# Four heads' probabilities transposed by VectorE and transfers, and the weighting with the values regrouped, in a two-layer graph attention kernel

## The chip, the cores and the metric

The program runs on one core of a Trainium2 chip. The time is that of one execution on the device in microseconds (us). Five engines work side by side, each through its own list of instructions: TensorE (PE; its weight loads are listed as PEld), VectorE (DVE), ScalarE (ACT), GpSimd (POOL) and SyncE (SP), which here issues every DMA transfer. They wait for each other by semaphores only.

## The reference

Two layers of pre-norm attention over 32 graphs of 256 nodes with 384 features, 12 heads of 32:

```python
h = jnp.maximum(_layernorm(x, axis=-1), 0.0)
x = x + layer(h, bias, Wq, Wk, Wv, bv, Wo, bo)      # twice; bias is 2 * adj in layer 0, adj in layer 1

q, k = x @ Wq.T, x @ Wk.T                           # split in 12 heads
v = x @ Wv.T + bv
a = einsum('bnhd,bmhd->bhnm', q, k) * SCALE + bias
a = where(all(a == 0, axis=-1), -inf, a)            # the guard: rows that are zero throughout
o = einsum('bhnm,bmhd->bnhd', nan_to_num(softmax(a, axis=-1)), v)
return o @ Wo.T + bo
```

All is float32. The projections and the scores are each made of three products of rounded high and low parts.

## The kernel before, in words

One layer of one graph is a *unit*: 64 units, the two layers of different graphs in turn. Work is pipelined over *slots*, one per unit: in a slot the kernel does the attention of one unit (`attend`), the projections of the next (`project`), the second half of the one before (`output`) and the normalisation of the one after next (`norm`). The order on each engine is written out by hand: each engine's `slot` function holds a list of (stage, unit, index), and each stage begins with the waits that it needs.

A head passes through these stages. PE makes its scores (`scores`, L647: 2 matmuls into one of two PSUM banks). VectorE adds the bias, negates, and takes the row minimum (`negate_scores`, L524: two instructions and two accumulator reads). ScalarE exponentiates (`exps`, L377) into one of four `prob` buffers. PE transposes the probabilities (`transposes`, L665: four 128x128 transposes into one of two PSUM banks). ScalarE copies the result to SBUF (`copy_probT`, L388), but VectorE copies heads 1 and 2 (L537). After four heads, a *group*, PE weights the values with them (`weigh_values`, L682, P.V. below: 16 matmuls into 32-row quadrants). PE's order may not run ahead of the others by more than these buffers: the scores of head h wait until head h-2 is negated.

For each group VectorE also works out the softmax denominators and the guard (`share`, L550 to L560), from sums that GpSimd folds (`add_half`, `add_rest`, L298 to L308); the last of its four instructions spreads one number per head over 32 columns. PE transposes the spread numbers (L738), ScalarE copies them (L421), VectorE multiplies (`scale_heads`, L570), GpSimd splits the product in high and low (L318, L321), and PE projects it out (`project_out`, L750).

The projections of the next unit run beside that. PE transposes the normalised rows (`transpose_rows`, L690); ScalarE rounds them (`rows_high`, L403) and VectorE takes the rest (`rows_low`, L492), for which the first `project_queries` (L710) waits. After the third pair of query and key matmuls ScalarE and VectorE split them (`qk_high`, L413; `qk_low`, L500), and SP sends them to the `stack` buffer with 12 transfers, three for each quadrant of 32 partitions (`stack_quadrant`, L234). The scores of the next unit's heads 0, 3, 6 and 9 wait for these. SP's list in a slot is: bias and rows of a later unit, a wait for the last `qk_low`, three quadrants, the output store, the fourth quadrant.

Of the kernel before, what the change touches and what calls it, by code (L numbers as in the profile page):

```python
# [18 lines left out]
DVE_COPY_HEADS = (1, 2)  # L19
# [4 lines left out]
class Unit:  # L24


    def __init__(self, k, units):
# [9 lines left out]

        self.own_rows = self.t in (2, units // 2 - 1)
# [14 lines left out]
def build(nc, x, adj, weights, biases, out):  # L53
# [8 lines left out]
    DVE_COPIES = len(DVE_COPY_HEADS)  # L62
    ACT_COPIES = HEADS - DVE_COPIES
# [3 lines left out]
    with ExitStack() as ctx:  # L67
# [6 lines left out]
        def sem(name):  # L74
# [11 lines left out]
        rows = [[sb(f"rows{l}{i}", [P, TILES, H]) for i in range(2)] for l in range(2)]  # L86

        own_rows = sb("own_rows", [P, TILES, H])
        bias = [sb(f"bias{i}", [P, TILES, N]) for i in range(4)]
# [5 lines left out]
        normed = sb("normed", [P, TILES, H])  # L95
# [8 lines left out]
        NEG, PROB, PROBT = 4, 4, 6  # L104
# [4 lines left out]
        neg_max = [sb(f"neg_max{i}", [P, HEADS, TILES]) for i in range(2)]  # L109
# [3 lines left out]
        quarter = sb("quarter", [P, GROUP, TILES, N // 4])  # L113
        eighth = sb("eighth", [P, GROUP, TILES, N // 8])
        total = sb("total", [P, TILES, GROUP])
        nonzero = [sb(f"nonzero{i}", [P, TILES, GROUP]) for i in range(2)]
        inverse = [sb(f"inverse{i}", [P, TILES, GROUP]) for i in range(2)]

        shares = sb("shares", [P, 2, TILES * GROUP, HEAD])
        sharesT = sb("sharesT", [P, N])  # L120
# [13 lines left out]
                   probT[:, :, :, :].rearrange("p a b c -> p (a b c)")[:, 3 * 512:3 * 512 + CH * H]]  # L134
# [3 lines left out]
        passed = sem("passed")  # L138

        w_loaded = [sem(f"w_loaded{i}") for i in range(4)]  # L140
        bias_rows_loaded = sem("bias_rows_loaded")
        rows_loaded = [sem(f"rows_loaded{i}") for i in range(2)]
        own_rows_loaded = sem("own_rows_loaded")
        bias_loaded = [sem(f"bias_loaded{i}") for i in range(4)]
        stacked = [sem(f"stacked{g}") for g in range(QUADS)]
        stored = [sem(f"stored{i}") for i in range(2)]
# [4 lines left out]
        qk_high_done = sem("qk_high_done")  # L151
        sharesT_done = sem("sharesT_done")
# [14 lines left out]
        dve_copy_done = sem("dve_copy_done")  # L167
# [31 lines left out]
        def rows_of(u):  # L199
            return own_rows if u.own_rows else rows[u.layer][u.t % 2]  # L200

        @block.sync
        def _(sync):
# [5 lines left out]
            def load_bias(u):  # L209

                sync.wait_ge(neg_done, u.before(4).count(2 * HEADS, 2 * HEADS))
                sync.dma_start(bias[u.k % 4][:, :, :],
                               adj[u.t].rearrange("(i p) k -> p i k", p=P)
                               ).then_inc(bias_loaded[u.k % 4], 16)

            def load_rows(u):

                if u.own_rows:
                    if u.t > 2:

                        sync.wait_ge(stored[0], 16 * 2)
                else:

                    sync.wait_ge(result_done, u.before(4).count(TILES, TILES))
                sync.dma_start(rows_of(u)[:, :, :],
                               x[u.t].rearrange("(i p) c -> p i c", p=P)
                               ).then_inc(own_rows_loaded if u.own_rows else rows_loaded[u.t % 2], 16)
# [27 lines left out]
            def slot(attend, project, output, norm):  # L255
                if norm is not None and norm.k > 1:
                    load_bias(norm)
                    if norm.layer == 0:
                        load_rows(norm)
                if project is not None:  # L260

                    sync.wait_ge(qk_low_done, project.count(CH, CH))
                    sync.sem_inc(passed, 1)
                    for g in range(QUADS - 1):
                        stack_quadrant(project, g)
                if output is not None and output.layer == 1:
                    sync.wait_ge(result_done, output.count(TILES, TILES))
                    sync.dma_start(out[output.t].rearrange("(i p) c -> p i c", p=P),
                                   rows_of(output)[:, :, :]).then_inc(stored[output.t % 2], 16)
# [4 lines left out]
            for i in range(2):  # L274
                sync.wait_ge(stored[i], 16 * (B // 2))

        @block.gpsimd
        def _(pool):
# [6 lines left out]
            def invert_deviation(u, _=0):  # L285

                pool.wait_ge(mean_done, u.count(TILES, TILES))
                pool.sem_inc(passed, 1)
# [5 lines left out]
            def add_half(u, step):  # L294

                pool.wait_ge(neg_done, u.count(2 * HEADS, 2 * step + 2))
                n = neg[:, step % NEG, :, :]
# [3 lines left out]
            def add_rest(u, g):  # L301
                pool.wait_ge(half_done, u.count(HEADS, GROUP * (g + 1)))
                nc.gpsimd.tensor_tensor(quarter[:, :, :, :], half[:, :, :, 0:N // 4], half[:, :, :, N // 4:N // 2],  # L303
# [3 lines left out]
                pool.wait_ge(guard_done, u.count(3 * GROUPS, 3 * g))  # L307
                nc.gpsimd.tensor_tensor(eighth[:, :, :, :], quarter[:, :, :, 0:N // 8], quarter[:, :, :, N // 8:N // 4],  # L308
                                        ALU.add).then_inc(eighth_done, 1)

            def split_heads(u, g):
                i = (u.k * GROUPS + g) % 2
                if g == 0:

                    pool.wait_ge(out_ready, u.before(1).count(TILES, TILES))
                pool.wait_ge(heads_done, u.count(GROUPS, g + 1))
                pool.sem_inc(passed, 1)
                nc.gpsimd.tensor_scalar(headsT_high[:, g, :], headsT[:, i, :], 1.0, 0.0, ALU.mult, ALU.add  # L318
                                        ).then_inc(heads_high_done, 1)
                pool.wait_ge(heads_high_done, u.count(GROUPS, g + 1))  # L320
                nc.gpsimd.tensor_tensor(headsT_low[:, g, :], headsT[:, i, :], headsT_high[:, g, :].bitcast(F32),  # L321
# [24 lines left out]
            def slot(attend, project, output, norm):  # L346
                for stage, u, i in (
                    (add_half, attend, 1), (add_half, attend, 2), (split_heads, output, 0), (add_half, attend, 3),
                    (add_rest, attend, 0), (split_heads, output, 1), (split_heads, output, 2),
                    (add_half, attend, 4), (add_half, attend, 5), (add_half, attend, 6), (add_half, attend, 7),  # L350
# [104 lines left out]
        def _(dve):  # L455
# [83 lines left out]

            def share(u, g):  # L540

# [274 lines left out]
```

## Time and profile before

| | |
|---|---|
| median of 3 runs | 1699.69 us (1699.46 to 1699.92) |
| the profiled execution | 1700.22 us, its span 1698.4 us |
| granted TensorE clock, mean | 0.994 |
| busy: PE, DVE, ACT, POOL | 98%, 85%, 82%, 80% |
| DMA engines busy with the one queue in use | 50.1% |
| transfers to `stack` | 768 of 192 KB, 4.1 us from issue to landing |

Busy shares are over the span. Matmuls are pipelined, so a mean duration is longer than the step from one matmul to the next; the chain of waits gives the step. A unit is a 64th of the work.

### The profile page before, as it was taken

The page shows a single profiled execution, that of the slowest core. Times are in us where ns is not written, and L with a number is a line of the kernel's source. Part 1 is how long each engine was busy: PE and PEld are TensorE (multiplying, and loading weights), DVE is VectorE, ACT ScalarE, POOL GpSimd, SP SyncE. Part 2 cuts the span into 40 slices and gives each one's busy share as a digit, 9 for nine tenths or more (in the row PEclk, how much of TensorE's full clock was granted, in tenths as well). Part 3 has the DMA queues.
Part 4 walks back from the last instruction along what each step waited for, and adds up shares of the span by engine and source line. Part 5 has one row for each costly group of instructions (what it writes and reads, how often), then busy time and mean ns, then how long its engine had stood idle before and what let it go on. Part 6 is the DMA issues. An engine that isn't in the chain of part 4 may idle for free.

```text
span 1698.4 us, 46980 instructions
## 1 busy us (share of the span) xinstructions
PE 1666.2 (98%) x14208; PEld 1506.1 (89%) x14208; DVE 1447.5 (85%) x5062; ACT 1398.5 (82%) x4361; POOL 1361.5 (80%) x1801
## 2 busy tenths in 40 slices
PE   6999999999999999999999999999999999999997
PEld 5899998998999999899989999999999999899995
DVE  5888888888888888888888888888888888888885
ACT  5888888888888888888888888888888888888885
POOL 4787887887887878878878878878788788788785
PEclk9999999999999999999999999999999999999998
DMA  7535446446355455464464554554544644645532
GB/s 232 112 90 139 113 104 144 100 117 139 90 132 129 94 137 117 100 144 105 112 143 94 123 134 95 131 122 99 140 112 105 144 101 116 143 93 125 128 76 73
DMA packets 92091, 201.51 MB, mean 119 GB/s; under 512 B 14529, under 2 KB 50881, under 8 KB 91841
## 3 DMA queue, kind: packets, MB, share of 16 engines
q1 hardware_dynamic: 91840, 198.50, 50.1%
q8 instruction: 117, 1.92, 0.5%
q14 instruction: 134, 1.09, 0.2%
HBM read 34.87 MB, written 12.58 MB: 28 GB/s over the span
## 4 chain that ended last, share of the span: by engine, by line
PE 94%; DVE 2%; issue 1%; POOL 1%; ACT 1%; DMA 0%; DVEq 0%; POOLq 0%; SPq 0%; ACTq 0%
PE misc_bank L710 25%; PE probT_bank L665 19%; PE misc_bank L750 12%; PE score_bank L647 11%; PE misc_bank L729 11%; PE values_bank L682 11%; PE values_bank L738 3%; PE misc_bank L690 2%; DVE neg L524 1%; DVE nonzero L554 0%; DMA prob<-w0k 0%; DVE rowsT_low L492 0%; ACT prob L377 0%; POOL quarter L303 0%; DVE shift L485 0%
## 5 line engine op out<-in xcount | busy, mean ns | idle before, releaser
L377 ACT ACTIVATE prob<-neg,neg_max 128x256 f32<-128x256 f32 x1536 | 765.5, 506 | 104.7 <-DVE neg_max L524 104.3
L524 DVE CUSTOM_DVE_ANT_0 neg<-score_bank,bias 128x256 f32<-128x256 f32 x1536 | 577.9, 419 | 169.5 <-PE score_bank L647 123.5
L298 POOL TENSOR_TENSOR half<-neg 128x256 f32<-128x256 f32 x768 | 552.1, 736 | 118.1 <-DVE neg_max L524 117.7
L665 PE MATMUL probT_bank<-identity,prob 128*128 128x128 f32 x3072 | 430.5, 272 | 3.7 <-ACT prob L377 1.9
L388 ACT ACTIVATE probT<-probT_bank 128x512 f32<-128x512 f32 x640 | 371.2, 591 | 49.8 <-PE probT_bank L665 33.5
L665 PEld LDWEIGHTS probT_bank<-identity,prob 128*128 128x128 f32 x3072 | 353.6, 141 | 7.0 <-ACT prob L377 4.2
L647 PE MATMUL score_bank<-stack 96*128 96x256 f32 x1536 | 342.2, 311 | 1.9 <-DMA stack<-split_qk 1.4
L377 ACT ACTIVATION_READ_ACCUMULATOR prob<-neg,neg_max 128x1 f32 x1536 | 300.4, 196 | 0.0
L303 POOL TENSOR_TENSOR quarter<-half 128x512 f32<-128x512 f32 x192 | 248.0, 1292 | 15.1
L647 PEld LDWEIGHTS score_bank<-stack 96*128 96x128 f32 x1536 | 232.8, 190 | 28.5 <-issue 26.6
L682 PE MATMUL values_bank<-probT,values 128*32 128x256 f32 x3072 | 205.6, 385 | 1.1 <-ACT probT L388 1.1
L413 ACT ACTIVATE split_qk<-misc_bank 128x512 fp32r<-128x512 f32 x192 | 114.8, 598 | 106.3 <-PE misc_bank L710 100.2
L308 POOL TENSOR_TENSOR eighth<-quarter 128x256 f32<-128x256 f32 x192 | 150.8, 785 | 20.4 <-DVE nonzero L554 9.8
L321 POOL TENSOR_TENSOR headsT_low<-headsT,headsT_high 128x256 fp32r<-128x256 f32 x192 | 141.6, 738 | 16.0
L554 DVE SCALAR_TENSOR_TENSOR nonzero<-total,neg_max 128x8 f32<-128x8 f32 x192 | 132.6, 691 | 6.6
L682 PEld LDWEIGHTS values_bank<-probT,values 128*32 128x32 f32 x3072 | 80.1, 109 | 64.3 <-issue 21.3
L500 DVE TENSOR_TENSOR split_qk<-misc_bank,split_qk 128x512 fp32r<-128x512 f32 x192 | 131.0, 682 | 4.8 <-ACT split_qk L413 4.8
L524 DVE DVE_READ_ACCUMULATOR2_ANT neg_max<- 128x1 f32 x1536 | 127.1, 83 | 0.0
L332 POOL TENSOR_TENSOR rows<-rows,o_bias 128x384 f32<-128x384 f32 x120 | 119.2, 1014 | 8.6 <-DMA o_bias<-b1o 8.6
L560 DVE SCALAR_TENSOR_TENSOR shares<-nonzero,inverse 128x256 f32<-128x256 f32 x192 | 116.4, 606 | 6.6
L289 POOL TENSOR_SCALAR var_eps<-mean_var 128x2 f32<-128x2 f32 x64 | 14.9, 232 | 120.6 <-DVE mean_var L479 120.6
L318 POOL TENSOR_SCALAR headsT_high<-headsT 128x256 fp32r<-128x256 f32 x192 | 93.8, 489 | 21.0 <-DVE headsT L570 15.6
(94 smaller groups left out, 3986.2 us busy)
## 6 DMA issues: line engine op xcount, KB each, us to landing
stack<-split_qk SPq DMA_DIRECT2D x768, 192.0 KB, 4.1
bias<-adj SPq DMA_DIRECT2D x64, 256.0 KB, 4.1
rows<-x SPq DMA_DIRECT2D x30, 384.0 KB, 4.9
out<-rows SPq DMA_DIRECT2D x30, 384.0 KB, 4.8
own_rows<-x SPq DMA_DIRECT2D x2, 384.0 KB, 5.5
out<-own_rows SPq DMA_DIRECT2D x2, 384.0 KB, 3.9
neg<-w0q SPq DMA_DIRECT2D x1, 576.0 KB, 4.7
prob<-w0k SPq DMA_DIRECT2D x1, 576.0 KB, 5.8
```

Source lines behind the costliest of these rows:

```text
L298: nc.gpsimd.tensor_tensor(half[:, step % GROUP, :, :], n[:, :, 0:N // 2], n[:, :, N // 2:N], ALU.add).then_inc(half_done, 1)
L303: nc.gpsimd.tensor_tensor(quarter[:, :, :, :], half[:, :, :, 0:N // 4], half[:, :, :, N // 4:N // 2], ALU.add).then_inc(quarter_done, 1)
L308: nc.gpsimd.tensor_tensor(eighth[:, :, :, :], quarter[:, :, :, 0:N // 8], quarter[:, :, :, N // 8:N // 4], ALU.add).then_inc(eighth_done, 1)
L377: nc.scalar.activation(prob[:, step % PROB, q, :], neg[:, step % NEG, q, :], ACT.Exp, scale=-1.0, bias=neg_max[u.k % 2][:, step, q:q + 1], ...
L388: nc.scalar.activation(probT[:, step % PROBT, :, :].rearrange("p a b -> p (a b)"), probT_bank[step % 2][:, :], ACT.Copy).then_inc(act_copy ...
L524: nc.vector.tensor_tensor_reduce(out=neg[:, step % NEG, q, :], in0=score_bank[step % 2][:, q * N:(q + 1) * N], in1=bias[u.k % 4][:, q, :], ...
L647: mm = nc.tensor.matmul(score_bank[step % 2][:, q * N:(q + 1) * N], stack[:, g, 0, c * N + q * P:c * N + (q + 1) * P], stack[:, g, 1, c * ...
L665: mm = nc.tensor.transpose(probT_bank[step % 2][:, k * N + q * P:k * N + (q + 1) * P], prob[:, step % PROB, q, k * P:(k + 1) * P], identit ...
L682: mm = nc.tensor.matmul(values_bank[i][a * HEAD:(a + 1) * HEAD, 0:N], values[u.k % 2][:, k, h * HEAD:(h + 1) * HEAD], probT[:, h % PROBT, ...
L710: mm = nc.tensor.matmul(into, w[:, k, cols], r[:, k, :], start=(k == 0 and n == 0), stop=(k == CH - 1 and n == 2))
L729: mm = nc.tensor.matmul(misc_bank[MISC["v"][i]][:, 0:H], r[:, k, where], w[:, k, :], start=(k == 0 and n == 0), stop=(k == CH - 1 and n == 2))
L750: mm = nc.tensor.matmul(misc_bank[MISC["out"][i]][:, 0:H], r[:, k, where], w[:, k, :], start=(k == 0 and n == 0), stop=(k == CH - 1 and n ...
```

## The change

Heads 0 to 3 are no longer transposed on PE. VectorE transposes the 32x32 blocks of each head's probabilities inside their quadrants (`turn_blocks`, one instruction of 128x512 per head, SBUF to SBUF, into `blocks`). When all four are done, SP moves the blocks to their quadrants with 16 transfers of 32 partitions x 2 x 1 KB (`move_blocks`), from `blocks` to `moved`, and P.V. reads `moved` with a strided pattern. ScalarE now copies all eight heads that PE still transposes; VectorE copies none. The buffer of the normalised rows lies inside `blocks`.

P.V. is done in two parts instead of three: group 1 alone (part 0, in the unit's own slot), groups 0 and 2 together (part 1, in the next slot). The stages behind it (transposing the shares, copying, scaling, splitting) follow the same two parts, with instructions of twice the width in part 1. The guard is folded: the row minimum and GpSimd's partial sums lie side by side, and one reduction by largest absolute value replaces a sum and a combination; the spreading over 32 columns goes from VectorE to ScalarE (`spread_shares`). There are four row buffers for both layers, three bias buffers instead of four, and eight `probT` buffers. The order of all engines is rewritten.

```diff
@@ sync @@
+            def move_blocks(u):
...
+                sync.wait_ge(heads_ready, u.before(1).count(PARTS, 2))
+                sync.wait_ge(blocks_done, u.count(MOVED, MOVED))
+                for to in range(QUADS):
+                    for of in range(QUADS):
+                        sync.dma_start(moved[to * HEAD:(to + 1) * HEAD, :, of, :],
+                                       blocks[of * HEAD:(of + 1) * HEAD, :, to, :]).then_inc(blocks_moved[to], 16)
...
+                if attend is not None:
+                    move_blocks(attend)
                 if project is not None:
                     sync.wait_ge(qk_low_done, project.count(CH, CH))
@@ scalar @@
+            def spread_shares(u, part):
+                act.wait_ge(shares_done, u.count(GROUPS, 3 if part else 2))
...
+                nc.scalar.activation(wide, tiny.to_broadcast([P, 1 + part, TILES * GROUP, HEAD]), ACT.Copy
+                                     ).then_inc(spread_done, 1)
@@ vector @@
-            def copy_probT(u, step):
...
+            def turn_blocks(u, step):
+                dve.wait_ge(exp_done, u.count(2 * HEADS, 2 * step + 2))
...
+                nc.vector.transpose(to, prob[:, step % PROB, :, :].rearrange("p q (b i) -> p q b i", i=HEAD)
+                                    ).then_inc(blocks_done, 1)
...
-                nc.vector.scalar_tensor_tensor(out=shares[:, i, :, :], in0=wide[0],
-                                               scalar=0.0, in1=wide[1], op0=ALU.not_equal, op1=ALU.mult
-                                               ).then_inc(shares_done, 1)
...
+                nc.vector.tensor_reduce(largest[:, g, :, :], guard[g][:, :, :, :], AX.X, ALU.max,
+                                        apply_absolute_value=True).then_inc(guard_done, 1)
@@ tensor @@
+            def weigh_moved(u, into):
+                for k in range(TILES):
+                    blocks_of = moved[:, k, :, :].rearrange("p a (h q i) -> p h q a i", h=MOVED, q=TILES)
+                    for h in range(MOVED):
+                        mm = nc.tensor.matmul(into[h * HEAD:(h + 1) * HEAD, :],
+                                              values[u.k % 2][:, k, h * HEAD:(h + 1) * HEAD],
+                                              blocks_of[:, h, :, :, :], start=(k == 0), stop=(k == TILES - 1))
+                return mm
...
-                    (scores, project, 0), (transpose_rows, norm, 0), (transpose_rows, norm, 1),
+                    (transpose_rows, norm, 0), (transposes, attend, 10), (transpose_rows, norm, 1),
```

PE where one slot passes into the next, before: the transposed rows (L690) are followed by a group's P.V. and its shares, then scores and the transposes of a head; L710 is the first query matmul.

```order
L690 MATMUL misc_bank<-identity,normed 128x128 [waits normed_done,values_done]
L690 MATMUL misc_bank<-identity,normed 128x128 x2
L682 MATMUL values_bank<-probT,values 32x256 [waits heads_done,dve_copy_done,act_copy_done]
L682 MATMUL values_bank<-probT,values 32x256 x7
L738 MATMUL values_bank<-identity,shares 128x128 [waits shares_done]
L738 MATMUL values_bank<-identity,shares 128x128
L647 MATMUL score_bank<-stack 128x256 [waits neg_done]
L647 MATMUL score_bank<-stack 128x256
L665 MATMUL probT_bank<-identity,prob 128x128 [waits dve_copy_done,act_copy_done,exp_done]
L665 MATMUL probT_bank<-identity,prob 128x128 x3
L647 MATMUL score_bank<-stack 128x256 [waits neg_done]
L710 MATMUL misc_bank<-rowsT_high,w_low_1q 128x256 [waits rows_low_done]
```

The same place now (`blocks` in L700 is the normalised rows; L658 a head's transposes, L646 scores, L720 the first query matmul).

```order
L700 MATMUL misc_bank<-identity,blocks 128x128 [waits normed_done,values_done]
L700 MATMUL misc_bank<-identity,blocks 128x128 x2
L646 MATMUL score_bank<-stack 128x256 [waits neg_done]
L646 MATMUL score_bank<-stack 128x256
L658 MATMUL probT_bank<-identity,prob 128x128 [waits act_copy_done,exp_done]
L658 MATMUL probT_bank<-identity,prob 128x128 x3
L646 MATMUL score_bank<-stack 128x256 [waits neg_done]
L646 MATMUL score_bank<-stack 128x256
L646 MATMUL score_bank<-stack 128x256 [waits neg_done,stacked1]
L646 MATMUL score_bank<-stack 128x256
L720 MATMUL misc_bank<-rowsT_high,w_low_0q 128x256 [waits rows_low_done]
```

P.V. and the transposed shares no longer stand between the rows and the first query matmul; three scores and one head's transposes do.

VectorE at the start of a slot, before: both halves of `rows_low` (L492) stand behind the first head's negation (L524).

```order
L524 ISA neg,neg_max<-score_bank,bias 128x256 [waits half_done,exp_done,bias_loaded1,scores_done]
L524 ISA neg,neg_max<-score_bank,bias 128x256
L570 TENSOR_TENSOR headsT<-values_bank,sharesT 128x256 [waits heads_split_done,sharesT_done,heads_ready]
L492 TENSOR_TENSOR rowsT_low<-misc_bank,rowsT_high 128x3x128 [waits rows_high_done] x2
L524 ISA neg,neg_max<-score_bank,bias 128x256 [waits half_done,scores_done,exp_done]
```

The same place now: L510 is `rows_low`, L541 a head's negation, L555 the new transpose.

```order
L510 TENSOR_TENSOR rowsT_low<-misc_bank,rowsT_high 128x3x128 [waits rows_high_done]
L541 ISA neg,guard<-score_bank,bias 128x256 [waits half_done,exp_done,scores_done]
L541 ISA neg,guard<-score_bank,bias 128x256
L510 TENSOR_TENSOR rowsT_low<-misc_bank,rowsT_high 128x3x128 [waits rows_high_done]
L541 ISA neg,guard<-score_bank,bias 128x256 [waits half_done,exp_done,scores_done]
L541 ISA neg,guard<-score_bank,bias 128x256
L555 STREAM_TRANSPOSE blocks<-prob 128x2x8x32 [waits blocks_moved2,blocks_moved3,blocks_moved1,rowsT_ready,blocks_moved0,exp_done]
```

The second `rows_low` now stands behind the second head's negation, and the new transposes stand among the negations of heads 2 to 5.

SP, before: the later unit's bias, then the stack transfers.

```order
L212 DMA bias<-adj 128x2x256 [waits neg_done]
L225 DMA rows<-x 128x2x384 [waits result_done]
L234 DMA stack<-split_qk 32x1536 [waits qk_low_done,scores_done]
L234 DMA stack<-split_qk 32x2x768 x2
L234 DMA stack<-split_qk 32x1536 [waits scores_done]
```

SP now, with the 16 moves (L234) in front of the stack transfers (L242).

```order
L215 DMA bias<-adj 128x2x256 [waits neg_done]
L222 DMA rows<-x 128x2x384 [waits stored3]
L234 DMA moved<-blocks 32x2x256 [waits blocks_done,heads_ready]
L234 DMA moved<-blocks 32x2x256 x15
L242 DMA stack<-split_qk 32x1536 [waits scores_done,qk_low_done]
L242 DMA stack<-split_qk 32x2x768 x2
```

The stack transfers are issued behind the moves, and the moves wait for VectorE's fourth transpose and for PE's part 1 of the unit before, which reads `moved`.

## Rows read from the trace of the kernel before

**Rows 1.** Page, part 1: busy us, share of the span, instructions.

```profile
PE 1666.2 (98%) x14208; PEld 1506.1 (89%) x14208; DVE 1447.5 (85%) x5062; ACT 1398.5 (82%) x4361; POOL 1361.5 (80%) x1801
```

**Rows 2.** Page, part 4: the chain of waits, share of the span.

```profile
PE 94%; DVE 2%; issue 1%; POOL 1%; ACT 1%; DMA 0%; DVEq 0%; POOLq 0%; SPq 0%; ACTq 0%
PE misc_bank L710 25%; PE probT_bank L665 19%; PE misc_bank L750 12%; PE score_bank L647 11%; PE misc_bank L729 11%; PE values_bank L682 11%; PE values_bank L738 3%; PE misc_bank L690 2%; DVE neg L524 1%; DVE nonzero L554 0%; DMA prob<-w0k 0%; DVE rowsT_low L492 0%; ACT prob L377 0%; POOL quarter L303 0%; DVE shift L485 0%
```

**Rows 3.** The same chain in order of time, two units: start us, us, what.

```profile
806.58 0.66 PE misc_bank L690 x6
...
808.61 0.24 PE score_bank L647 x2
808.85 0.44 PE probT_bank L665 x4
...
813.50 0.43 PE score_bank L647 x2
...
819.84 0.24 PE score_bank L647 x2
820.08 1.07 PE misc_bank L710 x9
...
835.33 0.07 issue
835.41 1.31 PE misc_bank L710 x9
...
860.37 0.24 PE score_bank L647 x2
```

**Rows 4.** Timeline of PE: the first unit's and the last unit's first scores.

```profile
27.38 0.51 PE L647 MATMUL score_bank<-stack 96*128 96x256 f32 x2 [1.44 <-DMA stack<-split_qk]
...
1659.78 0.49 PE L647 MATMUL score_bank<-stack 96*128 96x256 f32 x2
```

**Rows 5.** Groups by line: busy us, mean ns of one, idle before.

```profile
L537 DVE COPY probT<-probT_bank 128x512 f32<-128x512 f32 x128 | 87.4, 683 | 0.0
L682 PE MATMUL values_bank<-probT,values 128*32 128x256 f32 x3072 | 205.6, 385 | 1.1 <-ACT probT L388 1.1
L554 DVE SCALAR_TENSOR_TENSOR nonzero<-total,neg_max 128x8 f32<-128x8 f32 x192 | 132.6, 691 | 6.6
L303 POOL TENSOR_TENSOR quarter<-half 128x512 f32<-128x512 f32 x192 | 248.0, 1292 | 15.1
```

**Rows 6.** Timeline of DVE in one unit: start us, us, idle before.

```profile
810.61 0.20 DVE L550 RECIPROCAL inverse<-sums 128x8 f32<-128x8 f32 x1
...
811.12 0.41 DVE L554 SCALAR_TENSOR_TENSOR nonzero<-total,neg_max 128x8 f32<-128x8 f32 x1
811.57 0.42 DVE L560 SCALAR_TENSOR_TENSOR shares<-nonzero,inverse 128x256 f32<-128x256 f32 x1
811.91 0.42 DVE L524 CUSTOM_DVE_ANT_0 neg<-score_bank,bias 128x256 f32<-128x256 f32 x1
...
816.13 0.69 DVE L500 TENSOR_TENSOR split_qk<-misc_bank,split_qk 128x512 fp32r<-128x512 f32 x1
816.73 0.41 DVE L570 TENSOR_TENSOR headsT<-values_bank,sharesT 128x256 f32<-128x256 f32 x1
...
819.50 0.42 DVE L524 CUSTOM_DVE_ANT_0 neg<-score_bank,bias 128x256 f32<-128x256 f32 x1
819.85 0.08 DVE L524 DVE_READ_ACCUMULATOR2_ANT neg_max<- 128x1 f32 x1
820.29 0.42 DVE L524 CUSTOM_DVE_ANT_0 neg<-score_bank,bias 128x256 f32<-128x256 f32 x1 [0.36 <-PE score_bank L647]
...
834.24 1.02 DVE L492 TENSOR_TENSOR rowsT_low<-misc_bank,rowsT_high 128x384 fp32r<-128x384 f32 x2 [0.37 <-ACT rowsT_high L403]
```

**Rows 7.** SP line L234, the stack transfers' issues: duration ns min/median/max.

```profile
L234 SPq DMA_DIRECT2D stack<-split_qk x768: 553/764/2012, 22.5 to 1663.1; - x192
```

**Rows 8.** Timeline of SP: start us, us.

```profile
6.04 0.43 SPq L212 DMA_DIRECT2D bias<-adj  x1
...
47.73 10.44 SPq L234 DMA_DIRECT2D stack<-split_qk  x12
58.21 0.95 SPq L212 DMA_DIRECT2D bias<-adj  x1
```

**Rows 9.** SP's waits: us in total, times, longest.

```profile
SPq L263 <- DVE split_qk L500: 860.8, 64, 15.1
```

**Rows 10.** Page, part 6: KB each, median us from issue to landing.

```profile
stack<-split_qk SPq DMA_DIRECT2D x768, 192.0 KB, 4.1
```

More of the change, by code:

```diff
@@ L83, in build @@
         minus_half = sb("minus_half", [P, TILES])
-        rows = [[sb(f"rows{l}{i}", [P, TILES, H]) for i in range(2)] for l in range(2)]
-        own_rows = sb("own_rows", [P, TILES, H])
-        bias = [sb(f"bias{i}", [P, TILES, N]) for i in range(4)]
+        rows = [sb(f"rows{i}", [P, TILES, H]) for i in range(GRAPHS)]
+        bias = [sb(f"bias{i}", [P, TILES, N]) for i in range(3)]
         stats = sb("stats", [P, TILES, 6])
@@ L199, in rows_of, with part_groups @@
         def rows_of(u):
-            return own_rows if u.own_rows else rows[u.layer][u.t % 2]
+            return rows[u.t % GRAPHS]
+        def part_groups(part):
+            return slice(0, GROUPS, 2) if part else slice(1, 2)
         @block.sync
@@ L273, in _ @@
             program(slot)
[L274 to L275 removed]
+            for i in range(GRAPHS):
+                sync.wait_ge(stored[i], 16 * len(range(i, B, GRAPHS)))
         @block.gpsimd
@@ L394, in normalise @@
                 act.wait_ge(rowsT_ready, u.count(TILES, 0))
+                for moves in blocks_moved:
+                    act.wait_ge(moves, u.before(2).count(16 * QUADS, 16 * QUADS))
                 nc.scalar.activation(normed[:, i, :], rows_of(u)[:, i, :], ACT.Relu, scale=inv_dev[:, i:i + 1],
@@ L525, in negate_scores @@
                         out=neg[:, step % NEG, q, :], in0=score_bank[step % 2][:, q * N:(q + 1) * N],
-                        in1=bias[u.k % 4][:, q, :], scale=-2.0 if u.layer == 0 else -1.0, scalar=LARGEST,
-                        op0=ALU.add, op1=ALU.min, accum_out=neg_max[u.k % 2][:, step, q:q + 1]
+                        in1=bias[u.k % 3][:, q, :], scale=-2.0 if u.layer == 0 else -1.0, scalar=LARGEST,
+                        op0=ALU.add, op1=ALU.min, accum_out=guard[step // GROUP][:, step % GROUP, q, 0:1]
@@ L575, in result @@
                 dve.wait_ge(residual_done, u.count(1, 1))
[L576 to L580 removed]
+                r = rows_of(u)
+                nc.vector.tensor_tensor(r[:, i, :], misc_bank[MISC["out"][i]][:, 0:H], r[:, i, :], ALU.add
                                         ).then_inc(result_done, 1)
[L583 to L584 removed]
             def weights_low(i):
@@ L634, in _ @@
         def _(pe):
-            def copied(u, steps):
-                n = sum(s not in DVE_COPY_HEADS for s in range(steps))
-                return n, steps - n
             def scores(u, step):
```

308 lines of the change are left out of this document (150 added, 158 removed).

## The prediction

> **What bounds the kernel now.** I read the busy line first. PE is busy 98% of the span, VectorE 85%, the others less [rows 1]; a busy PE need not be the limit, so the chain of waits decides. It is 94% PE, and every large piece of it is a matmul line; the head transposes L665 are 19% [rows 2]. In order of time it runs through a whole unit with hardly a gap: one unit's second scores start at 808.61, those two units later at 860.37, so 25.88 us a unit, and the only foreign piece shown is 0.07 us of issue before the first query matmul [rows 3]. The first unit's first scores start at 27.38, the last unit's at 1659.78 [rows 4]: 63 steps of 25.91 us, and 66 us of start and end. So PE sets the pace, and what leaves its list is worth its full step as long as nothing else comes late.
>
> **What leaves PE.** A head's four transposes are a piece of 0.44 us in the chain [rows 3]. Four heads: 1.76 us a unit. Scores right behind a group's P.V. take 0.43, elsewhere 0.24 [rows 3]; with two of the three P.V. groups joined, one such switch of 0.19 goes. Together 1.95 us a unit. The number of P.V. matmuls is unchanged. Its moving operand for heads 0 to 3 becomes strided (runs of 32 numbers, 1 KB apart), and no row shows such a read: at best it costs what the 16 matmuls of a group cost now (205.6 us over 192 groups, 1.07 us [rows 5]), at worst, if the operand arrives at half the rate, one more microsecond a unit. I take nothing, since the groups that stay are the nearest row.
>
> **A new stall at the slot's start.** The order shows that P.V. and its shares no longer stand between the second row transposes and the first query matmul. Count from the end of those transposes. PE needs 0.24 + 0.44 + 0.24 + 0.24 = 1.16 us for the three scores and one head's transposes. The other path: scores of head 1 end at 0.24; VectorE begins 0.21 later (scores end at 820.08 [rows 3], negation starts at 820.29 [rows 6]); a head's negation is two steps of 0.35 (819.50 to 819.85 [rows 6]); then the second half of the low rows, 0.51 (half of 1.02 [rows 6]); and PE follows 0.15 later (835.26 to 835.41 [rows 6, 3]). That is 1.81, so PE waits up to 0.65 us. ScalarE's rounding of these rows is finished by then. The other end is 0, where PE loses that much elsewhere in the unit and arrives late anyway; the two don't add up. Each link has a row, so I stay near the upper end: 0.5.
>
> **VectorE.** It is busy 22.6 us a unit (1447.5 / 64 [rows 1]). It loses two copies (87.4 / 64 = 1.37 [rows 5]) and three spreadings of 0.34 (811.57 to 811.91 [rows 6]), 1.02. It gains four transposes of 512 elements. No row shows one. The nearest is the 512-element subtraction, 0.60 from its start to the next (816.13 to 816.73 [rows 6]); the shortest larger op is the spreading, 0.34 for 256; the slowest 512-element op from SBUF is GpSimd's, 1.29 [rows 5]. I take 0.6, so 2.4 a unit, and 22.6 remain, of 24.46 in the new unit: 93% where it was 87%. This fits, but only just. Two waits that the order adds cost nothing by this count: the transposes' wait for the moves of the unit before, which land in the slot before, and for the row transposes, which PE has done at the slot's start.
>
> A page speaks against the transposes. The fold's combination L554 takes 0.41 alone, but 0.69 on average [rows 6, 5]. The Trainium skill (SBUF — State Buffer, "SBUF: two separate sides") says that a VectorE op in a two-port mode or with two SBUF inputs shares a port pair with GpSimd, and that whoever comes first holds it for the whole instruction. L554 agrees; if the rule takes in the transpose as well, each waits 0.28 more, and the 22.6 become 23.7.
>
> **ScalarE and GpSimd.** ScalarE does two head copies fewer and two spreadings more, GpSimd the same splits in two wider pieces instead of three. Both are near zero change, and both have more room than VectorE (82% and 80% [rows 1]). If ScalarE's cover were gone, the exponentials of a head would come late for the transposes four heads on, which is VectorE's problem again.
>
> **SP.** In each unit SP waits 13.5 us for the last low queries (860.8 / 64 [rows 9]); the moves go into this wait. They can begin when VectorE has done the fourth transpose and PE part 1 of P.V. Counted from the second scores, PE is through P.V. at 0.24 + 0.44 + 0.24 + 0.24 + 0.5 + 3 x 1.07 + 2 x 0.24 + 2.0 = 7.35 us; VectorE's list up to the fourth transpose is 0.45 + four negations of 0.69 + 0.51 + one denominator and guard (810.61 to 811.57 without the spreading, 0.96 [rows 6]) and the 2.4 = 7.1. The stack transfers stand behind the moves. The next unit's first scores are due at 24.46 - 1.34 = 23.1 (0.24 of scores, 0.66 of row transposes and 0.44 of a head's follow up to the slot's end [rows 3]). With a landing time of 4.1 [rows 10] and three issues for a quadrant, the first stack issue must start by 23.1 - 4.1 - 1.2 = 17.8. So the 16 moves have 10.45 us, 0.65 each. What does an issue cost? At least 0.43 (an early bias load [rows 8]), 0.55 for the shortest stack issue and 0.76 for the median one [rows 7], 0.95 for a bias load behind a burst [rows 8]. Twelve stack issues take 10.44 us for 2.36 MB [rows 8], 226 GB/s, which looks like transfer speed rather than the cost of issuing. The moves bring a third of the bytes each, so I take 0.58 and 0.04 between two: 0.62, done at 17.3, half a microsecond ahead of the limit.
>
> The Trainium skill (DMA: Bandwidth & Descriptors, "Issuing engines are not separate DMA queues") calls the sequencer's time to initiate a DMA usually small relative to the DMA itself. By that rule the moves would take 4.6 us (1.05 MB at 226 GB/s) and this limit would vanish; the shortest issue of 0.55 doesn't agree, and I go by the row.
>
> **The sum.** -1.76 - 0.19 + 0.5 = -1.45 us a unit, 24.46 instead of 25.91; times 64 it is -92.8. The profiled execution took 1700.22, 1.8 around a span of 1698.4 and 0.5 above the median of the runs. Start and end keep their lengths. 1700.2 - 92.8 - 0.5 = 1607.
>
> **The rivals.**
> *No stall at all:* PE loses only what leaves its list, 1.95 a unit, 1700 - 125 = 1575. For it: the stall is one chain at one place; against it, every link has a row. With a full 0.65 it is 1617. This whole family, PE keeping the pace, is my forecast's.
>
> *SP becomes the bound (slower):* the moves are issued at 0.80 each (the median stack issue and the gap). They end at 20.2, 2.4 us behind the limit, and as the moves wait for P.V., the stack for the moves and the scores for the stack, this is added to every unit: 26.9, 1607 + 154 = 1761. The new time passes the old one from 0.74 an issue (0.65 + 1.45 / 16). Between 0.65 and 0.74 it only eats up the gain, 1607 to 1700. For it: the median row. Against it: the moves are small and start on an idle queue, and the first landings of a burst may be quicker than the median.
>
> *VectorE becomes the bound:* a transpose of 1.2 us (two passes, or the wait for GpSimd and more) makes VectorE's work 25.0 a unit, and with some 0.4 of waits that remain 25.4, 1668; with 1.29 or more it comes to no change. For it: an op without a row on an engine that is at 93%. Against it: its 512-element ops all lie near 0.6.
>
> *Strided P.V. at half rate:* +1.0 a unit, 1607 + 64 = 1671. Nothing in the trace speaks for it.
>
> **How the numbers follow.** PE keeps the pace with 0 to 0.65 of stall (1570 to 1625, likeliest 1607): 0.52. SP late but not past the old time: 0.11. SP past it: 0.14. VectorE the bound: 0.14, of which 0.10 faster, 0.02 no change, 0.02 slower. Strided P.V.: 0.05. Several small waits that together undo the gain: 0.04, split between no change and slower. About 0.2% (3.4 us) is what a measurement of this kernel can tell from no change. So faster 0.79, within 0.2% 0.05, slower 0.16. The range reaches from 1570 through most of the VectorE and mild SP cases to 1685 and leaves out the slow SP case and little else.
>
> **What would show it.** Right: L665's successor with 2048 transposes and still 0.44 a head in the chain; the chain over 90% PE; PE waiting for the low rows before the first query matmul, some 30 us in all; steps of 24.5 us between first scores. VectorE's transposes with a mean near 0.65, and SP's wait for the last low queries down to 1 or 2 us a unit. Wrong: PE's wait for `stack` transfers in every unit and SP's wait at that line near zero (SP); VectorE over 95% busy and PE's scores waiting for the negations (VectorE); P.V. of the moved heads longer than 1.07 a group (stride).

## The result and the profile after

The changed kernel took 1676.44 us (median of four runs, 1668.07 to 1677.46), the kernel before 1699.58 beside it: ratio 0.9854, interval 0.9822 to 0.9885. It is faster, but by 23 us instead of the forecast 93. The time lies inside the range of the prediction, 1570 to 1685, but it did not come about in the way that was held likeliest. The profiled execution has a span of 1674.2 us at a mean granted clock of 0.992, against 0.994 before, so the clock has no part in this.

The page of the kernel after: busy time, then the chain of waits by engine and by line.

```profile
PE 1579.8 (94%) x13184; PEld 1406.6 (84%) x13184; DVE 1352.4 (81%) x4934; ACT 1360.3 (81%) x4297; POOL 1316.7 (79%) x1673
...
PE 38%; SPq 37%; DMA 16%; issue 5%; ACT 2%; DVE 1%; POOL 0%; ACTq 0%; POOLq 0%; DVEq 0%
SPq L234 26%; DMA stack<-split_qk 16%; PE misc_bank L720 12%; SPq L242 11%; PE score_bank L646 6%; PE misc_bank L764 4%; PE probT_bank L658 4%; PE misc_bank L739 4%; PE values_bank L666 4%; PE values_bank L675 3%; ACT prob L390 1%; ACT probT L402 1%; PE misc_bank L700 1%; PE values_bank L752 1%; DMA prob<-w0k 0%
```

PE lost 86.4 us of busy time against [rows 1], but the chain that was 94% PE [rows 2] is now 38% PE, and over half of it is SP's issuing and the transfers that SP issues. All engines have become idler; a queue that does no arithmetic sets the pace. The largest piece, L234, is the line of the new moves; L242 is the stack's.

SP's timeline after, two units: start us, us, line.

```profile
803.80 10.84 SPq L234 DMA_DIRECT2D moved<-blocks  x16
814.74 10.19 SPq L242 DMA_DIRECT2D stack<-split_qk  x12
824.98 0.96 SPq L215 DMA_DIRECT2D bias<-adj  x1
825.98 1.00 SPq L222 DMA_DIRECT2D rows<-x  x1
829.11 11.16 SPq L234 DMA_DIRECT2D moved<-blocks  x16
840.37 7.26 SPq L242 DMA_DIRECT2D stack<-split_qk  x9
847.68 0.92 SPq L277 DMA_DIRECT2D out<-rows  x1
848.65 3.56 SPq L242 DMA_DIRECT2D stack<-split_qk  x3
```

From one batch of moves to the next it is 25.31 us (803.80 to 829.11). In the first of these units 10.84 + 10.19 + 0.96 + 1.00 = 23.0 of them are issuing: SP is 91% full there, with moves and stack back to back. Before, it stood still for 13.5 us a unit [rows 9]. Its waits after (us in total, times, longest):

```profile
SPq L231 <- DVE blocks L555: 93.6, 61, 3.6
SPq L242 <- PE score_bank L646: 57.3, 96, 1.6
SPq L234 <- PE values_bank L666: 45.8, 62, 2.9
SPq L215 <- DVE guard L541: 29.8, 44, 1.1
...
SPq L242 <- DVE split_qk L518: 9.8, 7, 6.1
```

The 860.8 us of [rows 9] have shrunk to 9.8, in 7 units: the low queries are nearly always ready before SP gets to them. What is left, 226.5 us in the first four rows or 3.5 a unit, are waits in the middle of a list that has no room for them. Two of the four are the moves waiting for the fourth transpose and for part 1 of P.V.

The chain in order of time shows who waits for SP (start us, us, what):

```profile
827.19 1.00 PE values_bank L675 x16
828.19 0.91 PE values_bank L666 x16
829.11 0.59 SPq L234
...
834.87 1.57 SPq L234
...
839.67 0.60 SPq L234
...
842.26 0.68 SPq L242
...
842.98 0.94 SPq L242
...
843.96 4.40 DMA stack<-split_qk
...
848.41 0.50 PE score_bank L646 x2
...
850.26 0.93 SPq L242
...
851.23 4.15 DMA stack<-split_qk
...
855.49 0.04 ACT split_qk L438
...
855.98 1.09 ACT prob L390 x4
...
857.12 0.66 PE probT_bank L658 x4
```

This is a ring: P.V. ends, the moves begin, the stack follows, then the next unit's scores and, through them, its P.V. Two links close it. The first is quadrant 1: head 3's scores at 848.41 wait for it. Quadrant 0 comes late as well, by about as much: head 0's scores at 845.08 wait for it (timeline of PE: start us, us, what, in brackets the wait before it).

```profile
845.08 0.50 PE L646 MATMUL score_bank<-stack 96*128 96x256 f32 x2 [0.49 <-DMA stack<-split_qk]
...
848.41 0.50 PE L646 MATMUL score_bank<-stack 96*128 96x256 f32 x2 [0.48 <-DMA stack<-split_qk]
```

The second link is quadrant 3, which is issued last; the copy L438 may overwrite the only `split_qk` when that quadrant has been read out, and the exponentials of a head, behind it in ScalarE's list, then come late for PE's transposes. The waits by line say the same (us in total, times, longest); the first row was 5.5 us in 11 waits before.

```profile
ACT split_qk L438 <- DMA stack<-split_qk: 96.5, 49, 3.5
...
PEld score_bank L646 <- DMA stack<-split_qk: 51.0, 75, 2.3
...
PE score_bank L646 <- DMA stack<-split_qk: 32.5, 61, 2.1
```

What the moves cost to issue, and how the stack's issues stand (ns min/median/max, two lines of SP, the second answering to [rows 7]):

```profile
L234 SPq DMA_DIRECT2D moved<-blocks x1024: 585/597/2040, 38.2 to 1655.9; - x171
```

```profile
L242 SPq DMA_DIRECT2D stack<-split_qk x768: 553/897/1899, 22.8 to 1642.3; - x192
```

The median move is 0.60, plus the 0.04 between two that I had put in. But in 44 of the 64 batches one issue takes over 1.0 us (1.57 at 834.87 in the chain), so 16 take 10.73 to 11.16 in the batches of this window, 0.67 to 0.70 each. The tail of a batch hurts more than its median shows.

### The profile page after: what moved, and what is told of

Same layout as the page of the kernel before. It is cut to its first block, busy times and chain, and to the rows that moved or that the text cites. A ratio compares the mean times of both kernels' runs of the same rounds, so it can differ in the third digit from the quotient of the medians.

```text
span 1674.2 us, 45828 instructions
## 1 busy us (share of the span) xinstructions
PE 1579.8 (94%) x13184; PEld 1406.6 (84%) x13184; DVE 1352.4 (81%) x4934; ACT 1360.3 (81%) x4297; POOL 1316.7 (79%) x1673
## 3 DMA queue, kind: packets, MB, share of 16 engines
q1 hardware_dynamic: 173760, 265.68, 67.8%
## 4 chain that ended last, share of the span: by engine, by line
PE 38%; SPq 37%; DMA 16%; issue 5%; ACT 2%; DVE 1%; POOL 0%; ACTq 0%; POOLq 0%; DVEq 0%
SPq L234 26%; DMA stack<-split_qk 16%; PE misc_bank L720 12%; SPq L242 11%; PE score_bank L646 6%; PE misc_bank L764 4%; PE probT_bank L658 4%; PE misc_bank L739 4%; PE values_bank L666 4%; PE values_bank L675 3%; ACT prob L390 1%; ACT probT L402 1%; PE misc_bank L700 1%; PE values_bank L752 1%; DMA prob<-w0k 0%
## 5 line engine op out<-in xcount | busy, mean ns | idle before, releaser
L390 ACT ACTIVATE prob<-neg,guard 128x256 f32<-128x256 f32 x1536 | 763.0, 509 | 0.1
L541 DVE CUSTOM_DVE_ANT_0 neg<-score_bank,bias 128x256 f32<-128x256 f32 x1536 | 572.9, 414 | 44.3 <-PE score_bank L646 44.0
L402 ACT ACTIVATE probT<-probT_bank 128x512 f32<-128x512 f32 x512 | 298.1, 596 | 90.1 <-PE probT_bank L658 89.4
L646 PE MATMUL score_bank<-stack 96*128 96x256 f32 x1536 | 335.2, 308 | 37.6 <-DMA stack<-split_qk 32.5
L658 PE MATMUL probT_bank<-identity,prob 128*128 128x128 f32 x2048 | 311.6, 275 | 32.9 <-ACT prob L390 22.9
L390 ACT ACTIVATION_READ_ACCUMULATOR prob<-neg,guard 128x1 f32 x1536 | 308.2, 201 | 0.0
L658 PEld LDWEIGHTS probT_bank<-identity,prob 128*128 128x128 f32 x2048 | 240.5, 140 | 57.0 <-ACT prob L390 29.5
L646 PEld LDWEIGHTS score_bank<-stack 96*128 96x128 f32 x1536 | 230.8, 191 | 64.0 <-DMA stack<-split_qk 51.0
L314 POOL TENSOR_TENSOR half<-half 128x512 f32<-128x512 f32 x192 | 247.4, 1289 | 15.1
L438 ACT ACTIVATE split_qk<-misc_bank 128x512 fp32r<-128x512 f32 x192 | 114.0, 594 | 111.3 <-DMA stack<-split_qk 96.5
L555 DVE STREAM_TRANSPOSE blocks<-prob 128x512 f32<-128x512 f32 x256 | 173.5, 696 | 1.7 <-ACT prob L390 0.5
L319 POOL TENSOR_TENSOR guard<-half 128x256 f32<-128x256 f32 x192 | 141.0, 734 | 15.1
L331 POOL TENSOR_TENSOR headsT_low<-headsT,headsT_high 128x256 fp32r<-128x256 f32 (+1 forms) x128 | 129.4, 1011 | 10.7
L666 PE MATMUL values_bank<-probT,values 128*32 128x256 f32 x2048 | 136.4, 384 | 0.0
L541 DVE DVE_READ_ACCUMULATOR2_ANT guard<- 128x1 f32 x1536 | 125.0, 81 | 0.0
```

The source lines that it names most:

```text
L314: nc.gpsimd.tensor_tensor(half[:, :, :, 0:N // 4], half[:, :, :, 0:N // 4], half[:, :, :, N // 4:N // 2], ALU.add).then_inc(quarter_done, 1)
L390: nc.scalar.activation(prob[:, step % PROB, q, :], neg[:, step % NEG, q, :], ACT.Exp, scale=-1.0, bias=guard[step // GROUP][:, step % GROU ...
L402: nc.scalar.activation(probT[:, n % PROBT, :, :].rearrange("p a b -> p (a b)"), probT_bank[n % 2][:, :], ACT.Copy).then_inc(act_copy_done, 1)
L541: nc.vector.tensor_tensor_reduce(out=neg[:, step % NEG, q, :], in0=score_bank[step % 2][:, q * N:(q + 1) * N], in1=bias[u.k % 3][:, q, :], ...
L555: nc.vector.transpose(to, prob[:, step % PROB, :, :].rearrange("p q (b i) -> p q b i", i=HEAD)).then_inc(blocks_done, 1)
L646: mm = nc.tensor.matmul(score_bank[step % 2][:, q * N:(q + 1) * N], stack[:, g, 0, c * N + q * P:c * N + (q + 1) * P], stack[:, g, 1, c * ...
```

## The experiments

The times are medians of four executions; the kernel before took 1699.26 to 1700.45 beside them, and the ratios are to that. There are three theories: SP's queue, by its number of issues; the bytes on the DMA engines; the compute engines' new order. The edits are against the changed kernel.

**The moves only once.** The first unit's moves are issued, and none after it; the waits of other engines for the later moves go with them.

```
 def move_blocks(u):
...
+    if u.k > 0:
+        return
     for to in range(QUADS):
```

> The 16 moves are issued for the first unit only; later units weight their values with the first unit's blocks, so the moves of 63 units are left out. Theory A (SP's queue is the bound: 16 issues of 0.64 us stand ahead of the stack transfers): SP is free, PE sets the pace, 1575 to 1625 us, and the scores' waits for stack transfers go. Theory B (the bytes of the moves crowd the DMA engines): the same here, 1575 to 1640. Theory C (the compute engines' new order is the bound and SP only follows it): 1655 to 1680.

Measured: 1604.45 us, ratio 0.9436 (0.9422 to 0.945). The chain's first row:

```profile
PE 91%; ACT 3%; issue 2%; DMA 1%; SPq 1%; DVE 1%; POOL 0%; ACTq 0%; POOLq 0%; DVEq 0%
```

So the compute engines, in their new order and with all their new work, run at 1604, where I had said 1607. The missing 72 us (1676.4 - 1604.5) belong to the moves, as issues or as bytes. PE's waits for `stack` fall from 32.5 us in 61 times to 4.7 in 3; ScalarE's wait at `split_qk` falls from 96.5 to 40.8, so that much of it stands there without the moves too.

**Half the bytes, half the number.** Two kernels with the same 512 KB a unit: 16 moves of one tile each (the slice `tiles`), or 8 moves of the full 64 KB.

```
 half_bytes: +    tiles = slice(0, TILES if u.k == 0 else 1)
 half_count: -        for of in range(QUADS):
             +        for of in range(QUADS if u.k == 0 else QUADS // 2):
```

> 16 moves as before, but after the first unit each carries one tile of two (32 KB instead of 64 KB); the second tile stays the first unit's. Theory A: the issue costs the same, so 1660 to 1680. Theory B: half the bytes, half the trouble, 1600 to 1645. Theory C: 1660 to 1680.

> 8 moves of 64 KB instead of 16 after the first unit (two source quadrants of four are left out). The same bytes as with half-size moves, half the issues. Theory A: SP saves 5.1 us a unit and falls behind PE, 1580 to 1625. Theory B: as with half-size moves, 1600 to 1645. Theory C: 1655 to 1680.

Measured: half the bytes 1665.88 us, 0.98 (0.9785 to 0.9815); half the number 1603.25 us, 0.9428 (0.9414 to 0.9442). The moves' line in the one and in the other (ns min/median/max):

```profile
L235 SPq DMA_DIRECT2D moved<-blocks x1024: 507/591/1851, 38.4 to 1646.9; - x171
```

```profile
L237 SPq DMA_DIRECT2D moved<-blocks x520: 585/597/1756, 38.1 to 1576.0; - x174
```

A move of 32 KB occupies SP for 0.591, one of 64 KB for 0.597. Bytes don't set this time, and with the same bytes on the DMA engines the halved number gives back all 72 us. Half the bytes in 16 moves gave back 10.6 (1676.4 - 1665.9); why these batches are a little shorter (10.45 for the whole one in SP's timeline, at 799.22) isn't shown. As the main cause the theory of bytes falls; that of SP's issues stands.

**Twelve moves.** Is the loss proportional to the number, or is there a point from which it begins?

```
-    for of in range(QUADS):
+    for of in range(QUADS if u.k == 0 else QUADS - 1):
```

> 12 moves of 64 KB instead of 16 after the first unit (one source quadrant of four is left out). 12 times 0.68 is 8.2 us. Theory A with a limit (the moves have some 10 us before the stack transfers come late): at PE's pace, 1600 to 1615, as with 8 moves. If SP's time counts in full instead, without a limit: halfway between 8 and 16 moves, near 1640.

Measured: 1605.4 us, 0.9444 (0.943 to 0.9458). 0, 8 and 12 moves cost the same within 2.2 us; the last four cost 71. SP still waits for the low queries in nearly every unit with 12 moves, about 1 us each, against 7 units with 16:

```profile
SPq L245 <- DVE split_qk L521: 61.0, 58, 6.5
```

So it is a limit, as the forecast had it, and it lies between 12 and 16 moves.

**Which link of the ring?** In store_last the output store (0.92 at 847.68), which stands ahead of quadrant 3 in every other unit, goes behind it. In alternate_tiles there are 16 moves of 32 KB which fill the two tiles of `moved` in turn, so that they need not wait for the P.V. in progress; P.V. reads the one tile for both. Half of the moved probabilities is left out. (Of this kernel only the changed wait is shown.)

```
 store_last:      -    if project is not None:          (behind the store)
                  +    if project is not None:          (ahead of it)
                           stack_quadrant(project, QUADS - 1)
 alternate_tiles: -    sync.wait_ge(heads_ready, u.before(1).count(PARTS, 2))
                  +    sync.wait_ge(heads_ready, u.before(2).count(PARTS, 2))
```

> The changed kernel with the output store behind the fourth stack quadrant instead of ahead of it. Theory A: in every second unit the last three stack transfers are issued 0.96 us earlier, so ScalarE's high queries, which wait for them, come earlier: 5 to 30 us below the changed kernel's 1676, 1646 to 1671. If only the moves ahead of the first quadrants count: 1670 to 1680.

> Compared with the half-size moves (1666 us): again 16 moves of 32 KB a unit, but into the two tiles of the moved buffer in turn, and P.V. reads only the tile of its unit, so the moves no longer wait for P.V. of the unit before (half of the moved probabilities is left out of the result). If the loop P.V. -> moves -> stack -> scores -> P.V. sets the unit's length: the moves start 0.7 us earlier, 43 us less, 1615 to 1640. If SP's own list is simply full, whatever it waits for: 1655 to 1670.

Measured: store_last 1665.48 us, 0.9793 (0.9773 to 0.9813), 11 less than the changed kernel. This kernel leaves nothing out, and it shows that the end of SP's list counts. alternate_tiles 1653.67 us, 0.9735 (0.9715 to 0.9755): only 12 less than half_bytes, where the ring through P.V. should have given 26 to 51. This is near the other case, SP's list being full whatever it waits for (1655 to 1670). Its chain shows what releases the moves now (start us, us, what):

```profile
817.29 2.80 POOL half L317 x4
...
820.43 0.08 DVE guard L549
...
821.41 0.68 DVE blocks L563
...
822.15 0.56 SPq L242
```

The moves now begin behind the fourth transpose instead of behind P.V. SP's wait for P.V. falls from 43.5 us in half_bytes to 11.3, and that for the transposes rises from 99.5 to 116.4: P.V. was the later of two links that lie close together. What stands behind the transposes is not settled. The chain goes from them to VectorE's negation and to GpSimd's fold (L317), which ends at 820.09; but VectorE itself is without a pause there, and one chain in one window doesn't say which of them holds the moves in the other units.

**Fewer issues for the same work.** Two versions that leave nothing out. Four transfers of 256 KB write the transposed blocks to memory outside the core, in the order in which P.V. wants them, and one of 1 MB brings them back: 5 issues instead of 16. In via_hbm the transfer back is issued behind the stack, in fetch_early ahead of it.

```
+    for of in range(QUADS):
+        sync.dma_start(scratch[u.k % 2][:, :, :, of, :]...,
+                       blocks[of * HEAD:(of + 1) * HEAD, :, :, :]).then_inc(blocks_out, 16)
+ def fetch_blocks(u):
+    sync.wait_ge(blocks_out, u.count(16 * QUADS, 16 * QUADS))
+    sync.dma_start(moved..., scratch[u.k % 2]...).then_inc(blocks_in, 16)
```

> All of the computation, but the blocks go out to HBM in 4 transfers of 256 KB and come back in one of 1 MB, behind the stack transfers: 5 issues instead of 16, twice the bytes, and only the last waits for P.V. of the unit before. Theory A: SP is relieved of some 7 us a unit, PE sets the pace, 1580 to 1630. Theory B: 2 MB a unit instead of 1, so 1680 to 1760. Theory C: 1655 to 1680.

> The way through HBM again, but the one transfer back is issued right behind the four out, ahead of the stack transfers, where SP idles 11 us a unit. If the 2004 us of the run before came from P.V. waiting for a transfer issued too late, and not from the 2 MB (theory A): 1595 to 1625, P.V.'s wait gone. If the bytes or the way through HBM are the price (theory B): above 1680.

Measured: via_hbm 2004.1 us, 1.1802 (1.1766 to 1.1837), slower than the kernel before and outside all three ranges. The transfer back leaves after the twelve stack issues, at 825.37, and lands 6.9 us after its issue in the median; P.V. of the moved heads (L682) starts at 832.90, and PE stands still until then (chain, start us, us, what):

```profile
817.09 1.00 PE values_bank L673 x16
...
827.40 5.50 issue
832.90 1.94 PE values_bank L682 x16
834.84 1.71 PE values_bank L673 x16
```

fetch_early: 1613.59 us, 0.9498 (0.9475 to 0.952), the best version that leaves nothing out, 63 us below the changed kernel. Its chain is PE's again:

```profile
PE 85%; DMA 6%; ACT 3%; issue 3%; DVE 2%; SPq 1%; POOL 0%; ACTq 0%; POOLq 0%; DVEq 0%
```

It moves 332.74 MB on SP's queue where the changed kernel moves 265.68, and is faster nevertheless: bytes are ruled out a second time as the cause of the 72 us. With the store last as well (fetch_store) it took 1618.87 us, 0.9528 (0.9512 to 0.9545), 0.9 above the case of PE's pace: where PE keeps the pace, an earlier end of the stack transfers is worth nothing.

> The way through HBM with the early transfer back (1613.6 us) and the output store behind the fourth quadrant. If what is left there is late stack transfers: 1600 to 1610. If it is PE's pace: 1608 to 1618.

**The stall at the slot's start.** On top of fetch_early (fetch_start) and of moves_once (start_once) the start of the slot is reordered.

```
 ScalarE  - (normalise, norm, 1), (rows_high, norm, 0), (copy_probT, attend, 9),
          + (normalise, norm, 1), (copy_probT, attend, 9), (rows_high, norm, 0),
 VectorE  - (negate_scores, attend, 0), (rows_low, project, 0), (negate_scores, attend, 1), (rows_low, project, 1),
          + (negate_scores, attend, 0), (rows_low, project, 0), (rows_low, project, 1), (negate_scores, attend, 1),
 PE       - (scores, attend, 2), (scores, attend, 3), (project_queries, project, 0),
          + (scores, attend, 2), (project_queries, project, 0), (scores, attend, 3),
```

> As fetch_early, and the slot's start is reordered: VectorE takes both halves of the low rows before the second head's negation, PE the first query matmul before the scores of head 3, ScalarE the copy of head 9 before the high rows. If the stall of the prediction (0.5 us a unit at the slot's start) is what is left between this and PE's own work: 0.3 to 0.5 us a unit, so 20 to 32 us below fetch_early, 1570 to 1600. If other waits take its place: no change to fetch_early.

> Moves for the first unit only (as in the run at 1604 us, the other units' moves left out) and the reordered start of the slot. If the 0.5 us stall at the slot's start is what stands between 1604 and PE's own work (1575): 1572 to 1590. If the reordering brings its own waits, as it may have in the reordered run through HBM: 1600 to 1640.

Measured: start_once 1598.07 us, 0.9404 (0.939 to 0.9418), 6.4 less than moves_once, 0.1 a unit; fetch_start 1636.04 us, 0.9614 (0.9587 to 0.964), slower than without the reordering. Both missed. In start_once PE waits for the same rows by a shorter path (start us, us, what):

```profile
808.01 0.50 ACT rowsT_high L431
...
808.54 0.57 DVE rowsT_low L513
...
809.24 1.31 PE misc_bank L723 x9
```

Rounding, subtraction and the gaps between them, 1.23 us, stand one behind the other here; this reordering doesn't shorten them. In fetch_start the chain goes through late exponentials and late low queries into a stack transfer of 6.06 us (818.28 to 824.34), so what PE might have gained was lost to the transfers. Why that order makes ScalarE late there isn't settled.

## Why the prediction was wrong, and where it was right

**What leaves PE, and the stall: the sum was right.** moves_once is the changed kernel without the moves, and it lost 1.51 us a unit (1698.4 - 1602.0 over 64) where the sum said 1.45. Taken from the 1.95 that leave PE's list, 0.44 remains; I had 0.5. This is the remainder of a sum and no measurement of the stall. A stall does stand where I had put it (start us, us, what; moves_once):

```profile
812.05 0.66 PE score_bank L649 x4
812.71 1.29 PE misc_bank L723 x9
```

VectorE starts the second low rows at 812.00 there and the query matmul follows at 812.71. Four scores take 0.48 elsewhere and nine query matmuls 1.07, so the stall is seen as stretched pieces, 0.40 in all, not as the 30 us of waiting that I had asked for. Of that, PE's weight loads show a part (us in total, times, longest):

```profile
PEld misc_bank L723 <- DVE rowsT_low L513: 11.9, 61, 1.6
```

Besides, PE waits 0.16 for ScalarE's copy of head 9 (9.8 us in 63 times), which the sum did not have. That the remainder came out so near to 0.5 is in part luck, and start_once, which takes the second negation out of this path, won only 0.1.

**Strided P.V.: right.** In the chain after, L675 with the strided operand takes 1.00 for 16 matmuls, as a group did before (L682 at 807.24), and L666 behind it 0.91; no further microsecond.

**VectorE's transposes: right.** 64 units of four (groups by line of the kernel after: busy us, mean ns of one | idle before):

```profile
L555 DVE STREAM_TRANSPOSE blocks<-prob 128x512 f32<-128x512 f32 x256 | 173.5, 696 | 1.7 <-ACT prob L390 0.5
```

A mean of 0.696 by itself; from its start to the next instruction it is 0.64 (823.73 to 824.37 in VectorE's timeline). None of them waited 0.28 for GpSimd: all 256 took between 0.660 and 0.714. VectorE came out at 85% of moves_once's span, not 93%: its busy time there, 1357.1 us, is 21.2 a unit where I had counted 22.6. Much of that gap is a step that I had left unchanged: the fold's combination, 0.691 on average before [rows 5], became L568, which takes 0.298 (groups by line, the same columns):

```profile
L568 DVE SCALAR_TENSOR_TENSOR share<-largest,inverse 128x8 f32<-128x8 f32 x192 | 57.2, 298 | 6.6
```

That is 1.18 us a unit (three times 0.393). The three spreadings, which I took off at 0.34 each, had a mean of 0.606 (L560 before), 0.80 more; the transposes' mean of 0.696 instead of 0.6 goes the other way, 0.38. The rival of VectorE is gone.

**SP: the step that failed** is "0.62, done at 17.3, half a microsecond ahead of the limit". The 72 us between moves_once and the changed kernel are all there. Three things were wrong in it.

First, the size. 16 moves took 10.7 to 11.2, not 9.95: 0.3 because the median is 0.60 and not 0.58, the rest because of the one long issue, and they began 7.7 behind the second scores instead of 7.35 (821.4 to 829.11). They ended at 18.9 (840.27). Against my own limit of 17.8 that is 1.1 late, and 64 x 1.1 = 70 us is about what was lost; that it fits so well is partly luck, since in this unit the scores wait 0.49 for quadrant 0 and 0.48 more for quadrant 1. The mechanism, moves behind P.V., stack behind moves, scores behind the stack, was in the text as a rival, with "between 0.65 and 0.74 it only eats up the gain" at 0.11; with 0.67 to 0.70 that is what happened. By that rival's own sum it is 1627 to 1658, and the later start adds 22 (64 x 0.35), 1649 to 1680. I gave it too little: the forecast's margin was 0.03 an issue, and the price of an issue had no closer row than those between 0.43 and 0.95.

Second, the limit was worked out for quadrant 0 alone. The chain shows the waits at quadrant 1 and at the release of `split_qk` by quadrant 3. In PE's list head 3's scores follow head 0's after 2.26 us (my 1.34 up to the slot's end and 0.24 + 0.44 + 0.24 behind it), while the three issues of quadrant 1 take some 2.6 (0.68 at 842.26, 0.94 at 842.98, a third near the median of 0.90, and the gaps). P.V., which stood between these scores before, is gone from there.

Third, I read the stack's 10.44 us for 12 issues as transfer speed, and so expected that smaller transfers would be issued faster. Those of 64 KB were, at 0.597 against 0.897 for the stack's 192 KB, but not for that reason, as half_bytes shows: 0.591 for half the bytes. What makes the stack's issues longer isn't settled. The Trainium skill (DMA: Bandwidth & Descriptors, "Issuing engines are not separate DMA queues") calls the time to initiate a DMA usually small beside the DMA itself. Here it isn't: 0.60 of issuing for a move that lands 2.0 us after it, 16 times a unit, and the kernel's time goes by it.

A count that I did not make would have warned me. I asked whether the moves fit between two events, but never added up SP's whole list: by my own figures 9.9 of moves, 10.4 of stack and 2 of loads, 22.3 of 24.46, on an in-order queue with four kinds of waits in it.

## What to carry to other kernels

A queue that only issues transfers is an engine with a budget: add up its issues for a unit by their own durations, tails included, and compare the sum and its waits with the pace before you put more into an idle stretch. When a transfer is delayed, check every consumer of it, the last quadrant and the release of its source too, not only the first. If the budget doesn't hold, fewer and larger transfers help even by a detour with more bytes: 5 issues took 63 us less than 16. Where they stand in the list matters as much: the same five, with the last one behind the stack, took 328 more. Issuing a part of the transfers from another engine was not tried.

## What was not expected of the hardware

The time to issue a transfer on SP did not depend on its size between 32 and 64 KB (0.591 and 0.597), and even 1 MB back from memory took 0.34 of SP (fetch_early; ns min/median/max), less than a 64 KB move inside the core:

```profile
L241 SPq DMA_DIRECT2D moved<-scratch x64: 327/342/348, 43.8 to 1587.9; - x64
```

In via_hbm, where it stands behind the stack's twelve, the same transfer took 0.88 in the median, so what stands ahead of it on the queue may count for more than its size; no run separates the two further.

In via_hbm PE's clock fell as well: its mean is 0.921. After the 5.50 us of standing still the granted clock was 0.50 (832.90 to 834.84) and 0.53 (834.84 to 836.55), the lower of the two levels 1.2 and 2.4 GHz; up to the wait (820 to 827) and from 836.6 on it was 1.00. There 16 P.V. matmuls took 1.94 and 1.71 where the changed kernel needs 1.00 and 0.91 at a granted clock of 1.00. So such a wait of PE is paid a second time behind it. The waits before L682 (us in total, times, longest):

```profile
PE values_bank L682 <- issue: 290.9, 64, 6.5
```

via_hbm lies 390.5 us above fetch_early (2004.1 - 1613.6). Waiting is 290.9 of them; the two slow P.V. groups, 0.94 and 0.80 more a unit than 1.00 and 0.91, would be another 111 if every unit were like this one, an estimate, which makes 402.
